# The beginning of a two-layer pair-product tower, with unit 0's operands replicated by TensorE

**Profiler page.** One profiled execution on the slowest core, in us unless ns is written; L12 is line 12 of the kernel. 1 busy time (PEld: TensorE's weight loads), 2 busy tenths in 40 slices (PEclk: granted clock), 3 DMA queues, 4 the chain that ended last, 5 costly groups with the idle time before them and its releaser, 6 DMA issues.

```text
span 773.4 us, 7945 instructions
## 1 busy us (share of the span) xinstructions
PE 731.3 (95%) x2542; PEld 456.6 (59%) x2542; DVE 675.1 (87%) x515; ACT 399.6 (52%) x570; POOL 576.2 (75%) x452
## 2 busy tenths in 40 slices
PE   0796899999999999999999999999999999999997
PEld 0343466566666666566666666566666666666755
DVE  1226799999999999999999999999999999999794
ACT  1014445656545655656555556556545566555563
POOL 6776678888778887888778887888778877544342
PEclk9999999999999999999999999999999999999999
DMA  4578799989878777788778787888877877875500
GB/s 124 135 182 192 175 215 205 216 207 214 193 168 192 183 186 182 185 214 213 175 165 195 186 193 171 206 212 193 176 176 191 193 182 180 212 203 123 130 1 1
DMA packets 101838, 136.21 MB, mean 176 GB/s; under 512 B 73147, under 2 KB 79726, under 8 KB 89860
## 3 DMA queue, kind: packets, MB, share of 16 engines
q1 hardware_dynamic: 91252, 131.75, 70.2%
q0 software_dynamic: 10240, 2.64, 3.7%
q10 hardware_dynamic: 304, 1.31, 0.7%
HBM read 127.46 MB, written 8.20 MB: 175 GB/s over the span
## 4 chain that ended last, share of the span: by engine, by line
PE 82%; POOL 6%; DMA 4%; DVE 3%; issue 3%; ACT 1%; SPq 0%; DVEq 0%; POOLq 0%
PE cur L545 16%; PE cur L554 13%; PE cur L555 13%; PE cur L525 13%; PE cur L528 10%; PE cur L561 7%; PE cur L535 6%; POOL emb L184 6%; DMA near<-x_dram 3%; PE mlp_ps L582 2%; DVE zr L468 2%; PE mlp_ps L590 1%; DVE zs L463 0%; DVE z L455 0%; DVE z_lo L476 0%
## 5 line engine op out<-in xcount | busy, mean ns | idle before, releaser
L184 POOL DMA_INDIRECT emb<-table,ids_sb x320 | 305.1, 953 | 84.5 <-issue 68.8
L193 POOL TENSOR_TENSOR z_plo<-zr,z_hi 128x1024 fp32r<-128x1024 f32 (+1 forms) x128 | 270.9, 2117 | 101.7 <-ACT z_hi L328 64.0
L323 ACT ACTIVATE z_hi<-zs 128x1024 fp32r<-128x1024 f32 x128 | 131.6, 1028 | 227.8 <-DVE zs L463 227.8
L554 PE MATMUL cur<-z_hi,w_hi 128*128 128x512 f32 x480 | 241.0, 502 | 0.0
L468 DVE TENSOR_TENSOR zr<-feat_rep,factor 128x1536 f32<-128x1536 f32 x128 | 223.3, 1745 | 0.0
L555 PE MATMUL cur<-z_hi,w_lo 128*128 128x512 f32 x480 | 190.0, 396 | 0.0
L476 DVE TENSOR_TENSOR z_lo<-zs,z_hi 128x1024 fp32r<-128x1024 f32 x128 | 155.3, 1213 | 11.3 <-PE cur L561 11.3
L463 DVE TENSOR_TENSOR zs<-feat_rep,factor 128x1024 f32<-128x1024 f32 x128 | 156.3, 1221 | 9.6 <-ACT factor L348 6.0
L545 PE MATMUL cur<-zr,w_sb 128*128 128x512 f32 x320 | 159.5, 596 | 4.4 <-DVE zr L468 4.1
L328 ACT ACTIVATE z_hi<-zr 128x1024 fp32r<-128x1024 f32 (+1 forms) x128 | 121.5, 949 | 40.1 <-DVE zr L468 35.7
L525 PE MATMUL cur<-z,w_sb 117*128 117x512 f32 x256 | 117.7, 603 | 7.5 <-DVE z L449 7.5
(11 more groups left out here) (51 smaller groups left out, 348.3 us busy)
## 6 DMA issues: line engine op xcount, KB each, us to landing
feat_rep<-x_dram SPq DMA_DIRECT2D x32, 1280.0 KB, 8.5
hid_rep<-h_dram SPq DMA_DIRECT2D x31, 1024.0 KB, 12.8
near<-x_dram SPq DMA_DIRECT2D x32, 936.0 KB
own<-x_dram SPq DMA_DIRECT2D x32, 234.0 KB
hop<-x_dram SPq DMA_DIRECT2D x32, 234.0 KB
emb<-table,ids_sb POOLq DMA_INDIRECT x320
h_dram<-act SPq DMA_DIRECT2D x30, 128.0 KB, 4.2
x_dram<-emb SPq DMA_DIRECT2D x32, 80.0 KB
```

What stands on the lines that cost most here:

```text
L184: nc.gpsimd.indirect_dma_start(emb[q][:, g, :], None, table, bass.IndirectOffsetOnAxis(ids_sb[:, k:k + 1], 0)).then_inc(gathered[q], 16)
L193: nc.gpsimd.tensor_tensor(z_plo[k % PLO_BUFS][:, 0:POOL_LO[t], :], zr[n % ZR_BUFS][:, 0:POOL_LO[t], :], z_hi[n % HI_BUFS][:, DVE_LO[t]:SPL ...
L323: nc.scalar.activation(z_hi[n % HI_BUFS][:, 0:DVE_LO[t], :], zs[:, 0:DVE_LO[t], :], ACT.Copy).then_inc(hi_made, 1)
L554: nc.tensor.matmul(cur1[:], w1_hi[:, S_AT[t] + s, :], z_hi[n % HI_BUFS][:, s, :], start=False, stop=False)
```

**Timings so far.**

| what | before |
|---|---|
| median of three executions | 774.3 us (771.87 to 775.38) |
| the profiled execution, its span | 775.23 us, 773.4 us |
| PE, DVE, ACT, POOL busy, share of the span | 95%, 87%, 52%, 75% |
| PE busy in tenths, 40 slices | 0796899999999999999999999999999999999997 |
| DVE busy in tenths, 40 slices | 1226799999999999999999999999999999999794 |
| PE busy from 100 to 120, from 200 to 600 us | 20.00 us, 400.00 us |
| first gathers on POOL, their starts | 5.52, 6.77, 8.02 us |
| far product (DVE, L455), mean of one | 1749 ns |
| DMA from 100 to 120 us | share 0.92, 214 GB/s |
| PE busy, DMA share from 70 to 80 us | 6.22 us, 0.97 (212 GB/s) |

**Task.**

```python
e = jnp.stack([tbl_0[ids[:, 0]], ..., tbl_38[ids[:, 38]]], axis=1)          # (1024, 39, 16)
z0 = einsum('bid,bjd->bdij', e, e).reshape(B, D, 39 * 39)
cur0 = relu(einsum('bdk,kl->bld', z0, W0))                                   # 128 rows
next_h, direct0 = split(cur0, 2, axis=1)                                     # 64 and 64
z1 = einsum('bid,bjd->bdij', e, next_h).reshape(B, D, 39 * 64)
cur1 = relu(einsum('bdk,kl->bld', z1, W1))
z = sum(concatenate([direct0, cur1], axis=1), axis=-1)
h = concatenate([z, dense_ctx], axis=1)
y = relu(relu(h @ W_top1 + b_top1) @ W_top2 + b_top2) @ W_top3
```

**Patch.** TensorE replicates unit 0's near rows (a matmul with 0/1 matrices, from `own_first`, into the PSUM tile `wide`) and unit 0's layer-0 result (into `factor`), so that unit 0 loads neither `near` nor `hid_rep`. Layer 1 of unit 0 begins before layer 0 of unit 1. In units 1 to 3 the near product of unit u+2 comes after one of the first tiles of layer 1 (`LATE_NEAR`), no longer before them, and layer 0 of u+2 within layer 1 of u. Unit 1's feature rows are asked for behind unit 2's `own`, `near` and `hop`, the store of unit 3's rows after them. GpSimd does 35 gathers before its first product, was 46, and 20 within unit 0, was 12. `zs` and `cur1` are now slices of `wide`. The 0/1 matrices are two new inputs, loaded ahead of W1.

```diff
-FIRST_GATHERS, POOL_GATHERS = 46, (2, 3, 3, 4)
+FIRST_GATHERS, UNIT0_GATHERS, POOL_GATHERS = 35, (3, 5, 6, 6), (2, 3, 3, 4)
+LATE_NEAR = {1: 1, 2: 0, 3: 0}
...
-FACTORS = [("own", 0, 0), ("hop", 0, 0), ("own", 1, 0), ("hop", 1, 0)]
-for _u in range(UNITS):
-    _own, _hop = ([("own", _u + 2, 0)], [("hop", _u + 2, 0)]) if _u + 2 < UNITS else ([], [])
+FACTORS = [("hid", 0, 0), ("hid", 0, 1), ("own", 1, 0), ("hop", 1, 0), ("hid", 0, 2), ("hid", 0, 3), ("own", 2, 0), ("hop", 2, 0)]
+for _u in range(1, UNITS):
     _hid = [("hid", _u, t) for t in range(TJ)]
-    FACTORS += _hid[:2] + _own + _hop + _hid[2:] if _u == 0 else _own + _hid[:1] + _hop + _hid[1:]
+    if _u + 2 < UNITS:
+        _n = LATE_NEAR.get(_u, -1) + 1
+        FACTORS += _hid[:_n] + [("own", _u + 2, 0)] + _hid[_n:_n + 1] + [("hop", _u + 2, 0)] + _hid[_n + 1:]
+    else:
+        FACTORS += _hid
 FACTOR_AT = {f: k for k, f in enumerate(FACTORS)}
...
+MOVED = [f for f in FACTORS if f[:2] != ("hid", 0)]
+MOVED_AT = {f: k for k, f in enumerate(MOVED)}
...
+        near_pick = hid_rep[0][0:PAIR0, 0, 0:NEAR * PAIR0].rearrange("p (n l) -> p n l", l=PAIR0)
+        hid_pick = hid_rep[0][HALF:P, 2, :].rearrange("p (t l) -> p t l", l=P)
+        hop_first = hid_rep[0][0:PAIR0, 1, :]
+        own_first = hid_rep[0][0:PAIR0, 3, :]
...
-        cur1 = ps("cur1", [P, U])
         factor = [ps(f"factor{k}", [P, U]) for k in range(2)]
-        zs = ps("zs", [P, DMAX, U])
+        wide = ps("wide", [P, NEAR, U])
+        zs = wide[:, 0:DMAX, :]
+        cur1 = wide[:, NEAR - 1, :]
...
-                    for _ in range(POOL_GATHERS[t]):
+                    for _ in range(POOL_GATHERS[t] if u else UNIT0_GATHERS[t]):
...
+            sp.dma_start(near_pick, sel_near).then_inc(picks_in, 16)
+            sp.dma_start(hid_pick, sel_hid).then_inc(picks_in, 16)
...
+            def load_first():
+                sp.wait_ge(x_stored[0], stored(0))
+                sp.dma_start(own_first, bass.AP(x_dram.tensor, 0, [[U, FIELDS], [0, CYC], [1, U]])).then_inc(own_first_in, 16)
+                sp.dma_start(hop_first, bass.AP(x_dram.tensor, HOP * U, [[U, FIELDS], [U, CYC], [1, U]])).then_inc(hop_first_in, 16)
+
             def load_pair(u):
                 sp.wait_ge(x_stored[u % EB], stored(u))
-                if u:
-                    sp.wait_ge(factor_moved, FACTOR_AT["hop", u - 1, 0] + 1)
+                if u > 1:
+                    sp.wait_ge(factor_moved, MOVED_AT["hop", u - 1, 0] + 1)
...
+                if u > 1:
+                    sp.wait_ge(z0_made, far_made(u - 1))
...
+                if u == 2:
+                    sp.wait_ge(z0_made, far_made(0))
+                    sp.wait_ge(near_spread, NEAR)
+                    sp.wait_ge(hid_spread, TJ)
+                elif u > 2:
+                    sp.wait_ge(factor_moved, MOVED_AT["hid", u - 2, TJ - 1] + 1)
+                sp.wait_ge(h_stored[u % 2], h_at(u))
...
             store_x(0)
-            load_pair(0)
+            load_first()
+            load_feat(0)
             store_x(1)
-            sp.wait_ge(near_in, 16)
-            sp.wait_ge(hop_in, 16)
-            load_feat(0)
             load_pair(1)
             store_x(2)
+            load_pair(2)
+            load_feat(1)
+            load_hidden(1)
             store_x(3)
-            load_pair(2)
-            load_hidden(1)
-            load_feat(1)
...
-            move("own", 0, 0)
-            move("hop", 0, 0)
-            relu0(0)
-            store_hidden(0)
-            move("own", 1, 0)
-            move("hop", 1, 0)
-            act.wait_ge(h_stored[0], 16)
-            act.dma_start(hid_rep[0][:], bass.AP(h_dram.tensor, 0, [
-                [TJ * U, GJ], [0, GI], [1, TJ * U]])).then_inc(hid_in[0], 16)
-            relu0(1)
-            store_hidden(1)
-            move("hid", 0, 0)
-            for u in range(UNITS):
-                round_hi(u, 0)
-                if u:
-                    relu1(u - 1)
-                if 0 < u < UNITS - 2:
-                    move("hop", u + 2, 0)
...
+            def unit_first():
+                relu0(0)
+                round_hi(0, 0)
+                round_phi(0, 0)
+                round_hi(0, 1)
+                move("own", 1, 0)
+                round_phi(0, 1)
+                move("hop", 1, 0)
+                round_hi(0, 2)
+                round_phi(0, 2)
+                relu0(1)
+                store_hidden(1)
+                move("own", 2, 0)
+                round_hi(0, 3)
+                round_phi(0, 3)
+                move("hop", 2, 0)
+                move("hid", 1, 0)
+
+            def unit_late(u):
+                if LATE_NEAR[u] == 1:
+                    move("hid", u, 1)
+                    round_hi(u, 0)
+                    relu1(u - 1)
+                    round_phi(u, 0)
+                    if u == 1:
+                        relu0(2)
+                    move("own", u + 2, 0)
+                    round_hi(u, 1)
+                    move("hid", u, 2)
+                    round_phi(u, 1)
+                    move("hop", u + 2, 0)
+                    round_hi(u, 2)
...
+            def make_z0_first():
+                dve.wait_ge(w0_folded, 1)
+                dve.wait_ge(own_first_in, 16)
+                dve.wait_ge(near_spread, 2)
+                times(z0[:, 0:2, :], wide[0:PAIR0, 0:2, :], own_first, 2).then_inc(z0_made, 1)
+                dve.wait_ge(near_spread, NEAR)
+                times(z0[:, 2:NEAR, :], wide[0:PAIR0, 2:NEAR, :], own_first, NEAR - 2).then_inc(z0_made, 1)
+                dve.wait_ge(hop_first_in, 16)
+                times(z0[:, NEAR:, :], wide[0:PAIR0, 0:FAR, :], hop_first, FAR).then_inc(z0_made, 1)
+
...
+            def unit_first():
+                make_z0_first()
+                sum0(0)
+                dve.wait_ge(feat_in[0], 16)
+                make_products(0, 0)
+                make_lo(0, 0)
+                make_products(0, 1)
+                make_lo(0, 1)
+                make_z0_near(1)
+                make_z0_far(1)
+                make_products(0, 2)
+                make_lo(0, 2)
+                make_products(0, 3)
+                make_z0_near(2)
+                make_lo(0, 3)
+                make_z0_far(2)
+                sum0(1)
+
+            def unit_late(u):
+                dve.wait_ge(feat_in[u % 2], 16 * (u // 2 + 1))
+                for t in range(TJ):
+                    make_products(u, t)
+                    make_lo(u, t)
+                    if t == LATE_NEAR[u]:
+                        make_z0_near(u + 2)
+                    elif t == LATE_NEAR[u] + 1:
+                        make_z0_far(u + 2)
+                        sum1(u - 1)
+                    if t == 0 and u < 3:
+                        sum0(u + 1)
+                if LATE_NEAR[u] == 0:
+                    sum0(u + 2)
+
...
+            def spread_near():
+                pe.wait_ge(picks_in, 32)
+                pe.wait_ge(own_first_in, 16)
+                for t in range(NEAR):
+                    nc.tensor.matmul(wide[0:PAIR0, t, :], near_pick[:, t, :], own_first, start=True, stop=True).then_inc(near_spread, 1)
+
+            def spread_hid(t):
+                if t < 2:
+                    pe.wait_ge(act0_done, 1)
+                elif t == 2:
+                    pe.wait_ge(z0_made, near_made(1))
+                else:
+                    pe.wait_ge(z0_made, far_made(1))
+                nc.tensor.matmul(factor[FACTOR_AT["hid", 0, t] % 2][:], hid_pick[:, t, :], act0[0][HALF:, :], start=True, stop=True).then_inc(hid_spread, 1)
+
             def layer0(u):
                 if u:
                     pe.wait_ge(act0_done, u)
-                pe.wait_ge(z0_made, 2 * u + 1)
+                    pe.wait_ge(z0_made, near_made(u))
                 for t in range(NEAR):
+                    if u == 0 and t % 2 == 0:
+                        pe.wait_ge(z0_made, t // 2 + 1)
                     nc.tensor.matmul(cur0[:], w0_sb[:, t, :], z0[:, t, :], start=t == 0, stop=False)
-                pe.wait_ge(z0_made, 2 * u + 2)
+                if u == 1:
+                    spread_hid(3)
...
                     if u == 0 and t == 1:
+                        keep_warm(3)
+                        spread_hid(2)
+                        layer0(1)
+                    elif u == 0 and t == 3:
                         layer0(2)
+                    elif u in LATE_NEAR and t == LATE_NEAR[u] + 1:
+                        layer0(u + 2)
 
...
-            pe.wait_ge(x_stored[0], stored(0))
+            pe.wait_ge(w1_parted, 1)
             keep_warm(8)
+            spread_near()
             layer0(0)
-            keep_warm(10)
-            layer0(1)
-            keep_warm(5)
-            pe.wait_ge(w1_parted, 1)
+            keep_warm(1)
+            spread_hid(0)
+            spread_hid(1)
+            keep_warm(2)
...
-                if 0 < u < UNITS - 2:
+                if max(LATE_NEAR) < u < UNITS - 2:
                     layer0(u + 2)
```

(145 more changed lines are left out.)

42 lines of the change are left out of this document (10 added, 32 removed).

**Predicted.** TensorE was taken as busy without a gap from about 100 us, so only the beginning could gain: 15 us of room less 2 us for GpSimd, 13 us gained. Forecast 761 us, range 753 to 769.

**Outcome.** Run time stayed within half a per cent, up by 0.38%.

| | before | after |
|---|---|---|
| median, 20 executions each | 774.36 us | 777.18 us (773.29 to 781.65) |
| ratio of after to before | | 1.0038, 95% interval 1.0024 to 1.0052 |
| the profiled execution, its span | 775.23 us, 773.4 us | 779.26 us, 777.5 us |

The account below looks back on a forecast made before the run.

Parts of the forecast that it names:

- Layer 1 of unit 0 some 17 us sooner: Unit 0's layer-0 result goes into PSUM by matmuls from about 40.5 us, so its layer 1 starts some 17 us sooner.
- Unit 1's first product at 74 in place of 88.7: Start of unit 1's layer-1 products: 74 us in place of 88.7, giving 15 us of room.
- Only 2 us taken back afterwards: Of the 15 us of room, GpSimd's gathers and pooled differences take back 2 us, leaving 13 us gained.
- GpSimd, priced at 2 us: Before unit 1, 55 gathers and four differences end at 81 us; units 1 to 3 need 23.5 each, against 22.
- The other side as forecast: Late gathers delay the store before unit 2's rows; units 1 to 3 each wait 6 us more: 779 us; slower 0.05.

**Why the prediction was wrong.**

The forecast was a lead of 15 us at the start of unit 1, less 2 us for GpSimd: 13 us gained. The main cause of the measured 777.2 us (774.4 before) is that both numbers were wrong. TensorE, which bounds the kernel, was only 7.7 us ahead of the kernel before when unit 0 was done, and units 1 to 5 gave back 11.7 us. Of these 7.0 went in units 2 and 3, where the new order makes TensorE idle twice in each, and 4.4 us of the 11.7 are half clock behind its waits (2.9 in unit 1, 1.5 in unit 2). These leads are of the profiled executions, which differ by 4.0 us where the medians differ by 2.8.

- **Layer 1 of unit 0 some 17 us sooner, since its operands no longer go by way of DRAM: right.** Its first product starts at 39.34 instead of 57.47 us.
- **Unit 1's first product at 74 in place of 88.7, taken as 15 us of room: the time nearly right, and the wrong thing to count.** It starts at 77.06, held by unit 1's hidden rows, which were asked for at 68.5 and in use from 76.4. The forecast took this product of VectorE as the measure of lead. But TensorE still had layer 0 of unit 2 to do, 6.0 us, which before was done by then. At equal work TensorE was 7.7 us ahead at the end of unit 0, half of the 15 forecast. This step of the sum failed first.
- **Only 2 us taken back afterwards: wrong, and the larger of the two errors.** The forecast put a price on GpSimd alone and none on the new order of units 1 to 3. TensorE's lead went 7.7, 4.6, 0.8, -2.4, -2.3, -4.0 us (ends of units 0 to 5, then constant to the end): 11.7 us given back. 7.0 of them fall in units 2 and 3, where the near product comes behind the first layer-1 tile (the late order). There the copy that the near product needs stands on ScalarE behind the relu that waits for TensorE to end the unit before, so TensorE idles 0.78 + 2.73 and 0.78 + 2.15 us, and in this execution half clock follows the first pair. With units 2 and 3 put back to the old order the kernel took 773.3 us instead of 777.2 (ratio to the kernel before 1.0006 instead of 1.0038, the intervals just overlapping); with unit 4 made late as well it took 779.0 (ratio 1.0087) and showed a third such pair (0.78 + 2.14).
- **The clock was left out.** After its waits TensorE ran at half clock (granted 0.50 from 75 to 80 us, 0.66 from 95 to 100, 0.72 from 120 to 125), which made layer 0 of unit 2 take 8.9 us. Eight more matmuls whose result nobody reads, put in the gaps, kept the clock up and brought 772.9 us (ratio 0.9998). The kernel before lost clock too (0.76 from 75 to 80, 0.79 from 95 to 100), but less.
- **GpSimd, priced at 2 us: named, yet not what decided.** Its pace was as forecast: the 55 gathers and the differences ahead of unit 1 ended at 82.7 us, 81 forecast. Its late low parts made TensorE wait 2.84 and 3.15 us. With fewer gathers ahead of these low parts, which removed both waits, the kernel took 775.5 us, not shown to differ from 777.2: unit 1's hidden rows came no earlier (first product at 76.53), and the wait moved to them.
- **The other side as forecast, late gathers holding up unit 2's stores, did not happen.** No store waited for a gather there, and unit 2's hidden rows were asked for at 89.7 us (90.0 before). With ScalarE's copy of them placed ahead of a relu VectorE used them 5.4 us sooner, and the time stayed at 777.5 us. But they came no sooner than before either. In all seven changed kernels they were asked for between 87.7 and 90.6 us, though the layer-0 result was stored at 81.0 to 85.7: SyncE issued the last three stores of unit 4's rows in between, and took 2.0 to 5.1 us for them. That may be what keeps the lead at the end of unit 1 to 10.2 us at most; no run isolates it.

The gains from undoing the late order and from keeping the clock up do not add. The old order with five unread matmuls took 773.5 us; the near rows of unit 4 then landed at 107.7 us and were waited for. Either edit alone makes up for the loss against the kernel before, and no kernel here kept the lead: the two best were level with before (772.9 us, ratio 0.9998, 0.9974 to 1.0022; 773.5 us, ratio 0.9996, 0.9973 to 1.0019). So the experiments account for 2.5 to 4 us of the 16 between forecast and measurement. Kernels that were 9 and 10 us ahead at the end of unit 1 were only 2 to 3 ahead from unit 8 on, still with the late order, and why the rest of a lead goes is read from the traces and not shown by an edit. How much of the last 1.6 us (unit 5) comes from the near rows of unit 7, for which VectorE waited 3.25 us, was not isolated either.

The transfers were not short of room over the late units: from 110 to 161 us the DMA share fell to 0.74 (0.90 before). From 90 to 100 us they were (share 1.00, before 0.98). Loads were asked for later, since the buffers that they fill and the relu ahead of them on SyncE's queue came later (14.7 us of waits for that relu in this stretch, 6.5 before). What this cost by itself was not isolated.

**What to carry to other kernels.**

Measure a lead on the engine that bounds the kernel, at equal work done, and not where the first instruction of a stage starts. When a product is moved behind a tile, look up in each in-order engine what its operand now stands behind: here a copy moved behind a relu that waits for the bounding engine itself, which makes a loop of 7 us through three engines with one tile to cover it. And price every new gap of TensorE twice, once as idle time and once as the half clock that may follow: the same gap of 2.73 us was followed by it in one profiled execution (5.3 us for the next tile) and not in another (3.8).

**What the runs showed of the hardware.**

The granted clock of TensorE changes from execution to execution of the same program, and the time tends to go with it: of the 20 executions of the changed kernel the nine with a mean granted clock of 0.995 or more averaged 775.8 us, the six at 0.991 or less 778.6. With eight unread matmuls the clock was 0.998 to 1.000 in all ten executions, and they lay between 772.38 and 775.62.

At the full clock fp32r matmuls of 512 columns started 0.23 to 0.24 us apart, at the half clock (1.2 instead of 2.4 GHz) 0.43. The Trainium skill, "TensorE: Matmul & The Clock Gate", section "Wait — 56ns, not 53.3ns?", gives 215.7 and 426.7 ns for 512 columns; at half clock the trace agrees, at full clock it shows some 7 to 11% more, and the measurement decides.
